# VectorE's chunks of a group one group later on GpSimd's sum: 20 j for ScalarE and 19 j for VectorE, two PSUM banks for the one and three for the other

## The chip, the cores and the metric

The kernel runs on one core of a Trainium2 chip. The metric is the device time of one launch in microseconds (us); lower is better. Five engines work side by side, each with its own instruction stream: TensorE (PE), VectorE (DVE), ScalarE (ACT), GpSimd (POOL) and SyncE (SP, which issues DMAs). They wait for each other on semaphores only.

## The reference

A recommendation model for B = 1024 rows. Each row looks up F = 39 embeddings of D = 16 numbers; three layers of a compressed interaction network work on them, and a small MLP ends it.

```python
e = jnp.stack([tbl_0[ids[:, 0]], ..., tbl_38[ids[:, 38]]], axis=1)     # 1024 x 39 x 16

def _cin_layer(X0, Xi, W, b):                                          # H = 128 rows of W
    Wr = W.reshape(H, F0_, Fi)
    return jnp.einsum('hjk,bjd,bkd->bhd', Wr, X0, Xi) + b[None, :, None]

X0 = embedded_features
Xi = X0
res = []
for W, b in Ws:                                                        # three layers
    Xi = _cin_layer(X0, Xi, W, b)
    res.append(Xi.sum(axis=2))
z = concatenate(res, axis=1)
h = jnp.concatenate([z, dense_ctx], axis=1)
h = jnp.maximum(h @ W_top1 + b_top1, 0.0)
h = jnp.maximum(h @ W_top2 + b_top2, 0.0)
y = h @ W_top3
```

The costly part is the second layer (called layer 1 in the kernel): for every row b and every d, the sum over 39 fields j and 128 channels k of W1[h, j, k] X0[b, j, d] x1[b, k, d].

## The kernel before, in words

**Tiles and groups.** 1024 rows are 8 tiles of 128 rows; a tile is 16 groups of 8 rows. A group's 8 rows by 16 d are 128 columns (b, d), so 128 groups in all. Tile 0 and tile 7 are written out; tiles 1 to 6 are a hardware loop (`Fori`), so every engine jumps back five times.

**Layer 1 of a group.** TensorE computes, for 4 fields j at a time (a chunk: 512 columns, one PSUM bank), Y[(b, d), j, h] = sum over k of x1[k, (b, d)] W1[k, j, h]. In 32-bit precision this takes three passes (`x1_hi` by `w1_hi`, `x1_hi` by `w1_lo`, `x1_lo` by `w1_hi`, L749). Ten chunks make a group (the last but one has 3 j). What is left is x2[(b, d), h] = b1 + sum over j of X0[b, j, d] Y[(b, d), j, h]: each j has its own number per partition, `x_bd[:, i, j]`. This sum is shared between three engines:

- ScalarE takes 6 chunks (24 j; `scale`, L431, one ACTIVATE for a j): it multiplies and writes to SBUF, five chunks into a ring `scaled` of 4 slots, the sixth into `parts`. Its chunks go through 3 PSUM banks (`y_act`).
- GpSimd adds the five ring chunks (`add`, L363, four adds of 128x512 for a group). Between the adds it issues the gathers of later tiles' embeddings (L348, an indirect DMA for a field; 39 for a tile, three in a group, in groups 0 to 4 and 8 to 15).
- VectorE takes 4 chunks (15 j; `multiply_add`, L585 and L587, one instruction for a j) into two accumulators, from 2 PSUM banks (`y_dve`). One group later it merges all partial sums: `merge_chunks` (L596, 512 wide), `merge_halves` (L602, 256), `merge_steps` (L609, 256), `x2_sum` (L616, 128).

**What else hangs on a group.** `g_matmul` (L760) multiplies x2 of group i - 2 by the block-diagonal `x_diag`; it stands on TensorE behind chunk 2 of group i and waits for `x2_sum`. ScalarE copies its bank out (`g_copy`, L414), and at a tile's end layer 2 (L770) and the MLP (L781 to L799) are slipped between the chunks of the next tile's groups 1 to 4. Layer 0 of a pair of groups (L728, seven matmuls of 256 columns) is slipped behind chunks 4, 5, 6, 8, 9 of an even group and 0, 1 of an odd one. VectorE makes its operands four groups ahead (`products`, L545 and L547); `x1_high` on ScalarE (L406) and `x1_low` on VectorE (L566) split its result, `res0_sum` (L558) sums it.

**What sets the order.** Each engine's stream is written out by hand in its `body(t, first, last)`; a wait holds all that stands behind it on that engine. VectorE's row for a group i is: its chunk 0, `products(i + 4)`, chunk 1, `x1_low` (odd i), `merge_chunks(i - 1)`, chunk 2, `merge_halves(i - 1)`, `res0_sum` (odd i), chunk 3, `merge_steps(i - 1)`, `x2_sum(i - 1)`.

The wait on a PSUM bank, and that of `g_matmul`, are these lines:

```python
wait(pe, s_scaled, t, GPT * AC, n + 1 - ACT_BANKS)
wait(pe, s_steps, t, GPT * STEPS, dve_steps(n - 1))
...
wait(pe, s_x2, t, GPT, i + 1)
wait(pe, s_gc, t, GPT, i)
```

## Time and profile before

| | |
|---|---|
| median of 3 runs | 1496.78 us (1495.8 to 1499.98) |
| the profiled execution's own time | 1498.4 us |
| its span, first to last instruction | 1496.6 us |
| mean granted clock of TensorE | 0.993 of full speed |
| busy: PE, DVE, ACT, POOL | 1332.5, 1184.9, 968.5, 1036.6 us |
| DMA queues' packets | 18% of 16 engines' span |
| DVE merges L609 and L616 | 128 each, 515 and 307 ns on average |

The span is 1.8 us shorter than the execution's own time: what lies around it. A busy share says how long an engine had something in hand; matmuls overlap, so PE's busy time is longer than the sum of their start-to-start distances. To see what a group costs, compare the starts of the first matmul of successive groups; to see why one is longer than another, look at the idle time in brackets and the engine named behind the arrow.

### The profile page before, as it was taken

How to read it: one execution, taken by the hardware profiler on the slowest of the kernel's cores; microseconds unless marked ns; L12 is line 12 of the kernel's file. 1: busy time of each engine (PE TensorE's matmuls, PEld its weight loads, DVE VectorE, ACT ScalarE, POOL GpSimd, SP SyncE). 2: the span in 40 equal slices, each digit the busy share in tenths (PEclk: the TensorE clock that was granted, in tenths of full speed). 3: DMA queues.
4: the chain of work that ended last, by engine and by line, in shares of the span. 5: the costliest groups of instructions: out<-in, count | busy, mean ns of one | idle time of the engine just before them, and what ended most of it. 6: DMA issues, size and time to landing. Idle time of an engine off the chain costs nothing.

```text
span 1496.6 us, 27659 instructions
## 1 busy us (share of the span) xinstructions
PE 1332.5 (89%) x6200; PEld 1071.3 (72%) x6200; DVE 1184.9 (79%) x2850; ACT 968.5 (65%) x3345; POOL 1036.6 (69%) x852
## 2 busy tenths in 40 slices
...
DMA packets 100444, 65.47 MB, mean 44 GB/s; under 512 B 70853, under 2 KB 77133, under 8 KB 99589
## 3 DMA queue, kind: packets, MB, share of 16 engines
...
q8 instruction: 64, 1.05, 0.3%
...
## 4 chain that ended last, share of the span: by engine, by line
PE 64%; DVE 17%; issue 13%; POOL 5%; DVEq 1%; DMA 0%; ACT 0%; POOLq 0%
PE y_act L749 23%; PE y_dve L749 15%; PE cin L728 12%; DVE parts L587 7%; PE g_ps L760 5%; PE misc L770 5%; POOL emb L348 4%; DVE parts L602 2%; DVE parts L609 2%; DVE parts L596 2%; PE misc L781 1%; DVE x L616 1%; DVE res L558 1%; DVE x_lo L566 1%; DVEq L89 1%
## 5 line engine op out<-in xcount | busy, mean ns | idle before, releaser
L431 ACT ACTIVATE scaled<-y_act,x_bd 128x128 f32<-128x128 f32 x2560 | 736.5, 387 | 398.2 <-PE y_act L749 381.3
L587 DVE SCALAR_TENSOR_TENSOR parts<-y_dve,x_bd,parts 128x128 f32<-128x128 f32 x1664 | 473.0, 339 | 146.8 <-PE y_dve L749 146.8
L363 POOL TENSOR_TENSOR parts<-parts,scaled 128x512 f32<-128x512 f32 x384 | 508.2, 1323 | 81.7 <-ACT scaled L431 66.2
L348 POOL DMA_INDIRECT emb<-in_tbl,ids_tile x336 | 360.8, 1074 | 72.3 <-issue 36.2
L749 PE MATMUL y_act<-w_hi,x_hi 128*128 128x512 f32 x768 | 387.2, 504 | 16.1 <-issue 8.1
L363 POOL TENSOR_TENSOR parts<-scaled 128x512 f32<-128x512 f32 x128 | 167.4, 1308 | 277.3 <-ACT scaled L431 261.6
L749 PE MATMUL y_act<-w_hi,x_lo 128*128 128x512 f32 x768 | 304.5, 397 | 0.0
L749 PE MATMUL y_act<-w_lo,x_hi 128*128 128x512 f32 x768 | 303.3, 395 | 0.0
L728 PE MATMUL cin<-z,w 117*128 117x256 f32 (+1 forms) x896 | 268.3, 381 | 0.0
L749 PE MATMUL y_dve<-w_hi,x_hi 128*128 128x512 f32 (+1 forms) x512 | 233.0, 455 | 19.7 <-DVE parts L587 19.7
L749 PE MATMUL y_dve<-w_hi,x_lo 128*128 128x512 f32 (+1 forms) x512 | 195.9, 383 | 0.0
L749 PE MATMUL y_dve<-w_lo,x_hi 128*128 128x512 f32 (+1 forms) x512 | 195.6, 382 | 0.0
L728 PEld LDWEIGHTS cin<-z,w 117*128 117x128 f32 (+1 forms) x896 | 170.2, 191 | 34.1 <-issue 0.7
L596 DVE TENSOR_TENSOR parts<-parts 128x512 f32<-128x512 f32 x128 | 185.7, 1451 | 1.1 <-POOL parts L363 1.1
L749 PEld LDWEIGHTS y_act<-w_hi,x_hi 128*128 128x128 f32 x768 | 145.3, 189 | 52.1 <-issue 9.7
L749 PEld LDWEIGHTS y_act<-w_hi,x_lo 128*128 128x128 f32 x768 | 145.3, 189 | 35.0
L749 PEld LDWEIGHTS y_act<-w_lo,x_hi 128*128 128x128 f32 x768 | 146.2, 190 | 30.3 <-issue 0.2
L431 ACT ACTIVATE parts<-y_act,x_bd 128x128 f32<-128x128 f32 x512 | 148.1, 395 | 12.2 <-PE y_act L749 12.0
L760 PE MATMUL g_ps<-x_diag,x 128*128 128x320 f32 x256 | 97.2, 462 | 62.6 <-DVE x L616 62.3
L602 DVE TENSOR_TENSOR parts<-parts 128x256 f32<-128x256 f32 x128 | 142.6, 1114 | 0.0
L749 PEld LDWEIGHTS y_dve<-w_hi,x_hi 128*128 128x128 f32 x512 | 96.6, 189 | 55.3 <-DVE parts L587 36.1
L545 DVE TENSOR_TENSOR z<-x_lay 117x512 f32<-117x512 f32 x128 | 124.8, 975 | 1.7 <-ACT x_lay L234 1.6
...
## 6 DMA issues: line engine op xcount, KB each, us to landing
x_lay<-x_f SPq DMA_DIRECT2D x558, 78.0 KB
...
x_diag<-x_bd SPq DMA_DIRECT2D x256, 9.8 KB
...
```

Of the source, the lines that this page charges most:

```text
L348: nc.gpsimd.indirect_dma_start(out=emb[:, f * D:(f + 1) * D], out_offset=None, in_=tables[f], in_offset=bass.IndirectOffsetOnAxis(ap=ids_t ...
L363: nc.gpsimd.tensor_tensor(out_, a, b, ALU.add).then_inc(s_pool, 1)
L431: ins = nc.scalar.activation(to[:, k * H:(k + 1) * H], y_act[(AC * i + m) % ACT_BANKS][:, k * H:(k + 1) * H], ACT.Copy, scale=x_bd[:, i, j ...
L545: nc.vector.tensor_tensor(to[:, 0:NB, :], lay[:, 0, :].unsqueeze(1).broadcast_to([KR, NB, P]), lay[:, NA:NA + NB, :], ALU.mult)
L587: ins = nc.vector.scalar_tensor_tensor(out=acc, in0=y, scalar=x, in1=b1_rows[:, :] if n == 0 else acc, op0=ALU.mult, op1=ALU.add)
L596: nc.vector.tensor_tensor(parts[:, i % 2, 2:OWN, :], parts[:, i % 2, 2:OWN, :], parts[:, i % 2, OWN:PARTS, :], ALU.add).then_inc(s_merge, 1)
L602: nc.vector.tensor_tensor(parts[:, i % 2, 2:4, :], parts[:, i % 2, 2:4, :], parts[:, i % 2, 4:OWN, :], ALU.add).then_inc(s_merge, 1)
L609: nc.vector.tensor_tensor(parts[:, i % 2, 2:4, :], parts[:, i % 2, 2:4, :], parts[:, i % 2, 0:2, :], ALU.add).then_inc(s_merge, 1)
L728: ins = nc.tensor.matmul(cin0, w0[0:rows, k, :], z[0:rows, pair % 2, k, :], start=(k == 0), stop=(k == KT - 1))
L749: ins = nc.tensor.matmul(bank[:, 0:hi - lo], x[:, i % 4 * P:(i % 4 + 1) * P], w[:, lo:hi], start=(p == 0), stop=(p == 2))
L760: nc.tensor.matmul(g_ps[:, 0:GB * FJ], x2[:, i % 2, :], x_diag[:, q % 2, i % QG, :, :], start=True, stop=True).then_inc(s_g, 1)
L770: ins = nc.tensor.matmul(misc[:, 0:P], w2[:, j, :], g_sb[:, j, :], start=(j == 0), stop=(j == F - 1))
```

## The change

ScalarE now has 5 chunks (j 0 to 19) and VectorE 5 (j 20 to 38, the last with 3 j). ScalarE's all go to the ring, which has 5 slots, and GpSimd adds the five into one slab of 512 columns. VectorE's chunks of a group are computed by TensorE one group later, in the order of `ORDER`, and VectorE adds them onto GpSimd's slab in place, 19 instructions of one form; the first of them waits for GpSimd's last add of that group. The four slabs and the bias, which lies between the slabs of even and odd groups, are summed by one `tensor_reduce`; the four merges and `x2_sum`'s add are gone. ScalarE's chunks have 2 PSUM banks and VectorE's 3. `g_matmul` stands behind position 4 of a group, layer 2 in group 2, the MLP in groups 3 to 5, the second half of `x_bd` in group 6. VectorE's chunks of the very last group follow behind the last tile.

The diff, cut to its core:

```diff
-CHUNKS = -(-F // JC)
-DVE_CHUNKS = [1, 4, 6, 9]
-ACT_CHUNKS = [0, 2, 3, 5, 7, 8]
-DC, AC = len(DVE_CHUNKS), len(ACT_CHUNKS)
-ACT_BANKS = 3
-SLOTS = 4
+AC, DC = 5, 5
+ORDER = [("act", 0), ("act", 1), ("dve", 0), ("act", 2), ("dve", 1),
+         ("act", 3), ("dve", 2), ("act", 4), ("dve", 3), ("dve", 4)]
+ACT_BANKS = 2
+DVE_BANK = [0, 1, 2, 0, 1]
+DVE_FREE = [-1, 0, -2, 1, 2]
+SLOTS = 5
 STEPS = F - AC * JC
-RING = AC - 1
-POOL_STEPS = RING - 1
-OWN = 2 + JC
-PARTS = OWN + JC
-MERGES = 3
+POOL_STEPS = AC - 1
+B1 = JC
+PARTS = 2 * JC + 1
...
-X_BD_PLACES = [11, 5]
+X_BD_PLACES = [11, 6]
...
+        def slabs(i):
+
+            first = i % 2 * (JC + 1)
+            return parts[:, first:first + JC, :]
...
-                    total = parts[:, i % 2, 2:OWN, :].rearrange("p s h -> p (s h)")
+                    total = slabs(i).rearrange("p s h -> p (s h)")
...
-                wait(act, s_yact, t, GPT * AC, PAIR * AC * (pair - 1))
+                wait(act, s_ydve, t, GPT * DC, PAIR * DC * (pair - 1))
...
-                c = ACT_CHUNKS[m]
                 wait(act, s_yact, t, GPT * AC, AC * i + m + 1)
-                if m < RING:
-
-                    q = RING * i + m - SLOTS
-                    n = POOL_STEPS * (q // RING) + max(q % RING - 1, 0) + 1
-                    wait(act, s_pool, t, GPT * POOL_STEPS, n)
-                    to = scaled[:, (RING * i + m) % SLOTS, :]
-                else:
-
-                    wait(act, s_x2, t, GPT, i - 1)
-                    to = parts[:, i % 2, OWN:PARTS, :].rearrange("p s h -> p (s h)")
...
-                        if m == 2:
+                        if m == 2 and i == 2 and not first:
+                            res1_copy(t - 1)
+                            res2_copy(t - 1)
+                        if m == 3:
                             if i > 1:
                                 g_copy(t, i - 2)
                             elif not first:
                                 g_copy(t - 1, GPT - 2 + i)
...
-                bank = y_dve[(DC * i + m) % 2]
-                for k, j in enumerate(chunk_j(DVE_CHUNKS[m])):
-                    n = JC * m + k
-                    acc = parts[:, i % 2, n % 2, :]
-                    y = bank[:, k * H:(k + 1) * H]
-                    x = x_bd[:, i, j:j + 1]
-
-                    wait(dve, s_steps, t, GPT * STEPS, STEPS * i + n - 1)
-                    if n == 0:
-
-                        wait(dve, s_x2, t, GPT, i - 1)
-                    if n == 1:
-                        ins = nc.vector.tensor_scalar(acc, y, x, None, ALU.mult)
-                    else:
-                        ins = nc.vector.scalar_tensor_tensor(out=acc, in0=y, scalar=x,
-                                                             in1=b1_rows[:, :] if n == 0 else acc,
-                                                             op0=ALU.mult, op1=ALU.add)
-                    ins.then_inc(s_steps, 1)
-
-            def merge_chunks(t, i):
-
-                wait(dve, s_scaled, t, GPT * AC, AC * (i + 1))
-                wait(dve, s_pool, t, GPT * POOL_STEPS, POOL_STEPS * (i + 1))
-                nc.vector.tensor_tensor(parts[:, i % 2, 2:OWN, :], parts[:, i % 2, 2:OWN, :],
-                                        parts[:, i % 2, OWN:PARTS, :], ALU.add).then_inc(s_merge, 1)
-
-            def merge_halves(t, i):
-
-                wait(dve, s_merge, t, GPT * MERGES, MERGES * i + 1)
-                nc.vector.tensor_tensor(parts[:, i % 2, 2:4, :], parts[:, i % 2, 2:4, :],
-                                        parts[:, i % 2, 4:OWN, :], ALU.add).then_inc(s_merge, 1)
-
-            def merge_steps(t, i):
-
-                wait(dve, s_merge, t, GPT * MERGES, MERGES * i + 2)
+                if m == 0:
+                    if i % (GPT // 2) == 0:
+                        wait(dve, s_xbd, t, 2, 1 + i // (GPT // 2))
+
+                    wait(dve, s_pool, t, GPT * POOL_STEPS, POOL_STEPS * (i + 1))
+                bank = y_dve[DVE_BANK[m]]
+                for k, j in enumerate(dve_j(m)):
+                    acc = slabs(i)[:, k, :]
+                    if m > 0:
+                        wait(dve, s_steps, t, GPT * STEPS, STEPS * i + JC * (m - 1) + k + 1)
+                    nc.vector.scalar_tensor_tensor(out=acc, in0=bank[:, k * H:(k + 1) * H], scalar=x_bd[:, i, j:j + 1],
+                                                   in1=acc, op0=ALU.mult, op1=ALU.add).then_inc(s_steps, 1)
+
+            def x2_sum(t, i):
+
                 wait(dve, s_steps, t, GPT * STEPS, STEPS * (i + 1))
-                nc.vector.tensor_tensor(parts[:, i % 2, 2:4, :], parts[:, i % 2, 2:4, :],
-                                        parts[:, i % 2, 0:2, :], ALU.add).then_inc(s_merge, 1)
-
-            def x2_sum(t, i):
-
-                wait(dve, s_merge, t, GPT * MERGES, MERGES * i + 3)
                 wait(dve, s_g, t, GPT, i - 1)
-                nc.vector.tensor_tensor(x2[:, i % 2, :], parts[:, i % 2, 2, :], parts[:, i % 2, 3, :],
-                                        ALU.add).then_inc(s_x2, 1)
+                first = i % 2 * JC
+                nc.vector.tensor_reduce(x2[:, i % 2, :], parts[:, first:first + JC + 1, :].rearrange("p s h -> p h s"),
+                                        AX_X, ALU.add).then_inc(s_x2, 1)
...
-                    if i % (GPT // 2) == 0:
-                        wait(dve, s_xbd, t, 2, 1 + i // (GPT // 2))
-                    multiply_add(t, i, 0)
+                    if before:
+                        multiply_add(*before, 0)
...
+                    if before:
+                        multiply_add(*before, 1)
...
-                        merge_chunks(*before)
-                    multiply_add(t, i, 2)
-                    if before:
-                        merge_halves(*before)
+                        multiply_add(*before, 2)
...
-                    multiply_add(t, i, 3)
                     if before:
-                        merge_steps(*before)
-                    if before:
+                        multiply_add(*before, 3)
+                        multiply_add(*before, 4)
                         x2_sum(*before)
...
-            merge_chunks(TILES - 1, GPT - 1)
-            merge_halves(TILES - 1, GPT - 1)
-            merge_steps(TILES - 1, GPT - 1)
+            for m in range(DC):
+                multiply_add(TILES - 1, GPT - 1, m)
...
-            def layer1_chunk(t, i, c):
-
-                if c == 0:
-                    wait(pe, s_x1lo, t, PPT, i // PAIR + 1)
-                if c in ACT_CHUNKS:
-                    n = AC * i + ACT_CHUNKS.index(c)
-                    bank, ready = y_act[n % ACT_BANKS], s_yact
-
-                    wait(pe, s_scaled, t, GPT * AC, n + 1 - ACT_BANKS)
-                else:
-                    n = DC * i + DVE_CHUNKS.index(c)
-                    bank, ready = y_dve[n % 2], s_ydve
-
-                    wait(pe, s_steps, t, GPT * STEPS, dve_steps(n - 1))
-                lo, hi = chunk_j(c)[0] * H, (chunk_j(c)[-1] + 1) * H
+            def three_passes(bank, i, js):
+
+                lo, hi = js[0] * H, (js[-1] + 1) * H
                 for p, (x, w) in enumerate(((x1_hi, w1_hi), (x1_hi, w1_lo), (x1_lo, w1_hi))):
                     ins = nc.tensor.matmul(bank[:, 0:hi - lo], x[:, i % 4 * P:(i % 4 + 1) * P], w[:, lo:hi],
                                            start=(p == 0), stop=(p == 2))
-                ins.then_inc(ready, 1)
+                return ins
+
+            def act_chunk(t, i, m):
+                if m == 0:
+                    wait(pe, s_x1lo, t, PPT, i // PAIR + 1)
+                n = AC * i + m
+
+                wait(pe, s_scaled, t, GPT * AC, n + 1 - ACT_BANKS)
+                three_passes(y_act[n % ACT_BANKS], i, act_j(m)).then_inc(s_yact, 1)
+
+            def dve_chunk(t, i, m):
+
+                wait(pe, s_steps, t, GPT * STEPS, dve_steps(DC * i + DVE_FREE[m]))
+                three_passes(y_dve[DVE_BANK[m]], i, dve_j(m)).then_inc(s_ydve, 1)
...
-                    for c in range(CHUNKS):
+                    before = (t, i - 1) if i > 0 else None if first else (t - 1, GPT - 1)
+                    for c, (to, m) in enumerate(ORDER):
...
-                        layer1_chunk(t, i, c)
+                        if to == "act":
+                            act_chunk(t, i, m)
+                        elif before:
+                            dve_chunk(*before, m)
...
-                        if c == 2:
+                        if c == 4:
...
-                            if i == 1 and c >= 6:
-                                layer2(t - 1, range(10 * (c - 6), min(10 * (c - 6) + 10, F)))
-                            if i == 2 and c in (4, 5, 6, 8):
+                            if i == 2 and c < 4:
+                                layer2(t - 1, range(10 * c, min(10 * c + 10, F)))
+                            if i == 3 and c in (4, 5, 6, 8):
                                 top1(t - 1, (4, 5, 6, 8).index(c))
-                            if i == 3 and c in (5, 6):
-                                top2(t - 1, c - 5)
-                            if i == 4 and c == 5:
+                            if i == 4 and c in (2, 3):
+                                top2(t - 1, c - 2)
+                            if i == 5 and c == 5:
                                 top3(t - 1)
...
-            g_matmul(TILES - 1, GPT - 2)
+            for m in range(DC):
+                dve_chunk(TILES - 1, GPT - 1, m)
+                if m == 1:
+                    g_matmul(TILES - 1, GPT - 2)
```

First place: VectorE, one even group in tile 0. `parts` holds the partial sums, `y_dve` VectorE's PSUM banks, `x` in the last row is x2. Before:

```order
L587 SCALAR_TENSOR_TENSOR parts<-y_dve,x_bd,b_rows 128x128
L585 TENSOR_SCALAR parts<-y_dve,x_bd 128x128
L587 SCALAR_TENSOR_TENSOR parts<-y_dve,x_bd,parts 128x128 x2
L545 TENSOR_TENSOR z<-x_lay 117x4x128
L547 TENSOR_TENSOR z<-x_lay 117x3x128
L587 SCALAR_TENSOR_TENSOR parts<-y_dve,x_bd,parts 128x128 x4
L596 TENSOR_TENSOR parts<-parts 128x512
L587 SCALAR_TENSOR_TENSOR parts<-y_dve,x_bd,parts 128x128 x4
L602 TENSOR_TENSOR parts<-parts 128x256
L587 SCALAR_TENSOR_TENSOR parts<-y_dve,x_bd,parts 128x128 x3
L609 TENSOR_TENSOR parts<-parts 128x256
L616 TENSOR_TENSOR x<-parts 128x128
```

The same stretch of VectorE's stream now (lines of the changed kernel):

```order
L583 SCALAR_TENSOR_TENSOR parts<-y_dve,x_bd,parts 128x128 x4
L545 TENSOR_TENSOR z<-x_lay 117x4x128
L547 TENSOR_TENSOR z<-x_lay 117x3x128
L583 SCALAR_TENSOR_TENSOR parts<-y_dve,x_bd,parts 128x128 x15
L591 TENSOR_REDUCE x<-parts 128x128
```

The four adds L596, L602, L609 and L616 are gone, 15 instructions on PSUM have become 19, and all 19 are of the group before.

Second place: TensorE at the turn from an odd to an even group, with the semaphores that an instruction waits for in brackets. Before, from the even group's first chunk on:

```order
L749 MATMUL y_act<-w_hi,x_hi 128x512 [waits scaled,x1_lo_made]
L749 MATMUL y_act<-w_lo,x_hi 128x512
L749 MATMUL y_act<-w_hi,x_lo 128x512
L749 MATMUL y_dve<-w_hi,x_hi 128x512 [waits dve_steps]
L749 MATMUL y_dve<-w_lo,x_hi 128x512
L749 MATMUL y_dve<-w_hi,x_lo 128x512
L749 MATMUL y_act<-w_hi,x_hi 128x512 [waits scaled]
L749 MATMUL y_act<-w_lo,x_hi 128x512
L749 MATMUL y_act<-w_hi,x_lo 128x512
L760 MATMUL g_ps<-x_diag,x 128x320 [waits x_diag_loaded_odd,g_written,x2_made]
```

Now, from the even group's third chunk on (two chunks for ScalarE stand ahead of it):

```order
L707 MATMUL y_dve<-w_hi,x_hi 128x512 [waits dve_steps]
L707 MATMUL y_dve<-w_lo,x_hi 128x512
L707 MATMUL y_dve<-w_hi,x_lo 128x512
L707 MATMUL y_act<-w_hi,x_hi 128x512 [waits scaled]
L707 MATMUL y_act<-w_lo,x_hi 128x512
L707 MATMUL y_act<-w_hi,x_lo 128x512
L707 MATMUL y_dve<-w_hi,x_hi 128x512 [waits dve_steps]
L707 MATMUL y_dve<-w_lo,x_hi 128x512
L707 MATMUL y_dve<-w_hi,x_lo 128x512
L698 MATMUL cin<-z,w 128x256 [waits res0_made,x1_lo_made,z_made]
L731 MATMUL g_ps<-x_diag,x 128x320 [waits x_diag_loaded_odd,g_written,x2_made]
```

The matmul on x2 has moved from behind the third chunk to behind the fifth, and the fourth chunk, for ScalarE, is the third one through ScalarE's two banks.

## Rows read from the trace of the kernel before

**Rows 1.** Waits: engine, line, waited for: us in total, times, longest.

```profile
POOL parts L363 <- ACT scaled L431: 327.8, 178, 8.6
PE g_ps L760 <- DVE x L616: 62.3, 51, 3.2
PE y_dve L749 <- DVE parts L587: 19.7, 25, 1.8
```

**Rows 2.** Timeline, first matmul of groups 6 to 15 of tile 3, then tile 4.

```profile
673.72 0.39 PE L749 MATMUL y_act<-w_hi,x_hi 128*128 128x512 f32 x1
683.37 0.58 PE L749 MATMUL y_act<-w_hi,x_hi 128*128 128x512 f32 x1
691.78 0.39 PE L749 MATMUL y_act<-w_hi,x_hi 128*128 128x512 f32 x1
701.97 0.58 PE L749 MATMUL y_act<-w_hi,x_hi 128*128 128x512 f32 x1
710.38 0.39 PE L749 MATMUL y_act<-w_hi,x_hi 128*128 128x512 f32 x1
722.61 0.58 PE L749 MATMUL y_act<-w_hi,x_hi 128*128 128x512 f32 x1
731.84 0.39 PE L749 MATMUL y_act<-w_hi,x_hi 128*128 128x512 f32 x1
743.21 0.58 PE L749 MATMUL y_act<-w_hi,x_hi 128*128 128x512 f32 x1
751.62 0.39 PE L749 MATMUL y_act<-w_hi,x_hi 128*128 128x512 f32 x1
763.80 0.58 PE L749 MATMUL y_act<-w_hi,x_hi 128*128 128x512 f32 x1
774.71 0.79 PE L749 MATMUL y_act<-w_hi,x_hi 128*128 128x512 f32 x1 [2.33 <-issue]
```

**Rows 3.** Timeline, first matmul of tile 1 and of tile 7.

```profile
243.72 0.39 PE L749 MATMUL y_act<-w_hi,x_hi 128*128 128x512 f32 x1
1300.55 0.39 PE L749 MATMUL y_act<-w_hi,x_hi 128*128 128x512 f32 x1
```

**Rows 4.** Groups by line: count | busy us, mean ns | idle before, releaser.

```profile
L587 DVE SCALAR_TENSOR_TENSOR parts<-y_dve,x_bd,parts 128x128 f32<-128x128 f32 x1664 | 473.0, 339 | 146.8 <-PE y_dve L749 146.8
L596 DVE TENSOR_TENSOR parts<-parts 128x512 f32<-128x512 f32 x128 | 185.7, 1451 | 1.1 <-POOL parts L363 1.1
L602 DVE TENSOR_TENSOR parts<-parts 128x256 f32<-128x256 f32 x128 | 142.6, 1114 | 0.0
L545 DVE TENSOR_TENSOR z<-x_lay 117x512 f32<-117x512 f32 x128 | 124.8, 975 | 1.7 <-ACT x_lay L234 1.6
L547 DVE TENSOR_TENSOR z<-x_lay 117x384 f32<-117x384 f32 x128 | 82.6, 645 | 0.0
L558 DVE TENSOR_REDUCE res<-cin 128x16 f32<-128x256 f32 x64 | 26.3, 412 | 0.2
L414 ACT COPY g_sb<-g_ps 128x320 f32<-128x320 f32 x128 | 98.9, 773 | 4.8 <-PE g_ps L760 4.8
```

**Rows 5.** Timeline, start of tile 0 on TensorE, ScalarE and GpSimd.

```profile
81.68 0.47 PE L749 MATMUL y_act<-w_hi,x_hi 128*128 128x512 f32 x1 [1.23 <-issue]
82.73 1.14 ACT L431 ACTIVATE scaled<-y_act,x_bd 128x128 f32<-128x128 f32 x4 [2.88 <-PE y_act L749]
93.59 1.27 POOL L363 TENSOR_TENSOR parts<-scaled 128x512 f32<-128x512 f32 x1
98.70 2.74 POOL L363 TENSOR_TENSOR parts<-parts,scaled 128x512 f32<-128x512 f32 x2
102.57 1.29 POOL L363 TENSOR_TENSOR parts<-scaled 128x512 f32<-128x512 f32 x1
```

**Rows 6.** Timeline, VectorE: one chunk's four instructions in tile 3.

```profile
769.17 1.13 DVE L587 SCALAR_TENSOR_TENSOR parts<-y_dve,x_bd,parts 128x128 f32<-128x128 f32 x4 [0.79 <-PE y_dve L749]
```

**Rows 7.** Timeline, SyncE's queue: the next tile's first layout, in tile 3.

```profile
692.97 14.33 SPq L279 DMA_DIRECT2D x_lay<-x_f  x18
```

46 lines of the change are left out of this document (23 added, 23 removed).

## The prediction, made before the changed kernel was run

> **What bounds the kernel now.** The table of the page came first: TensorE is busy for 1332.5 of 1496.6 us, the most of all engines, and VectorE for 1184.9. Then the waits: TensorE stands 62.3 us for x2 (51 times) and 19.7 us for VectorE's PSUM banks (25 times), 82.0 us in 76 waits [rows 1]; GpSimd's 327.8 us of waiting for ScalarE are idle time of an engine that is fed slower than it works [rows 1]. Then the starts of successive groups. Groups 6 and 7 of tile 3 take 9.65 and 8.41 us, groups 9 and 13 again 8.41, but groups 8, 10, 12 and 14, even ones with the same matmuls as group 6, take 10.19, 12.23, 11.37 and 12.18 [rows 2]: 0.54 + 2.58 + 1.72 + 2.53 = 7.4 us in one tile that are no matmuls. So the kernel is TensorE's stream plus its waits for VectorE. A clean pair of groups is 9.65 + 8.41 = 18.06 us, 9.03 for a group; an ordinary tile takes (1300.55 - 243.72) / 6 = 176.1 us [rows 3], 11.0 for a group with all that is slipped in.
>
> Prices on TensorE: an even group has five matmuls of layer 0, an odd one two, so one is (9.65 - 8.41) / 3 = 0.41 us; `g_matmul`, 320 columns instead of 256, is some 0.52 (estimate); what is left of an odd group, 8.41 - 0.82 - 0.52, is 9.75 chunks of 0.725 us.
>
> **VectorE's work.** Why is x2 late? VectorE's four merges cost 1.45 and 1.11 [rows 4] and 0.52 and 0.31 us (the table): 3.39 us in each group, three of them ahead of `x2_sum`, in the same row as the chunks that TensorE's banks wait for. They go. A chunk's four instructions take 1.13 us, one 0.339 [rows 4, 6], so a further one costs (1.13 - 0.34) / 3 = 0.264; 19 instead of 15 are 5.0 instead of 4.0 us. The products stay at 0.98 + 0.65 [rows 4]; `x1_low` and `res0_sum`, in odd groups, are some 0.4 a group (0.41 is measured for the second [rows 4], the first estimated alike). New is a `tensor_reduce` of 640 numbers, read at steps of 512 bytes. The trace has none. The contiguous one reads 256 in 0.41 us: by count 1.03; ScalarE's copy that writes at 512-byte steps takes 0.77 for 320: by count 1.55 [rows 4]; below a 128-wide add, 0.31, it cannot be, as it reads five times as much. I take 1.0, from the only reduce there is. VectorE: before 4.0 + 1.6 + 0.4 + 3.4 = 9.4 us a group, now 5.0 + 1.6 + 0.4 + 1.0 = 8.0, against 9.03 of TensorE. It is no longer the tighter engine.
>
> L602 and L609 are the same add of 256, yet take 1.11 [rows 4] and 0.52 us: something holds the first one. The Trainium skill (SBUF — State Buffer, "Who interferes with whom") says that a VectorE instruction with two SBUF inputs is held by a GpSimd one that reads SBUF, and that one with a single SBUF input and `tensor_reduce` are not; by that the merges' excess goes for good and the reduce is never held. Were the reduce held like L602 (0.6 us more), VectorE would stand at 8.6, still under 9.03.
>
> **TensorE.** Its matmuls are the same in number and size, so this part of the sum is zero. What moves is what it waits for, position by position:
> - `g_matmul(i - 2)` stands behind position 4, 5 x 0.725 = 3.6 us into group i. The last chunk of group i - 2 leaves TensorE at the end of group i - 1; three instructions and the reduce later, some 2 us into group i, x2 is there. The 62.3 us go, with 1.6 us to spare.
> - VectorE's chunks 3 and 4 need the banks of chunks 0 and 1, computed six positions (4.3 us) earlier, with 1.13 us of adding each: the 19.7 us go, as long as chunk 0's adding is not late. It now waits for GpSimd's last add. ScalarE's last chunk stands at position 7; with 1.14 us for its scaling, GpSimd's add of 1.3 [rows 5] ends about 2 us into the next group, when TensorE has just finished chunk 0 (position 2, 2.2 us). Behind that wait stand products, `x1_low` and the other chunks; chunk 3's bank is needed 5 us later and `x1_low` at the end of an odd group, so it can be 2 us late for nothing.
> - ScalarE's third chunk of a group (position 3) needs the bank of its first. ScalarE starts 1.05 us after TensorE starts a chunk and takes 1.14 [rows 5]: 2.19 us, against 3 x 0.725 = 2.18 in an even group; in an odd one two matmuls of layer 0 lie between. So an even group loses between 0 and 0.4 us with the restart; I take 0.2, 8 times a tile: 1.6.
>
> **GpSimd.** Same four adds and three gathers: its first group takes 102.57 - 93.59 = 8.98 us, 98.70 + 2.74 - 93.59 = 7.85 to the last add [rows 5]. That is just TensorE's 9.03, and only 13 groups of 16 have gathers; ScalarE's ring has a fifth slot. 0.5 us a tile for what it is late.
>
> **SyncE.** `x_bd`'s second half comes a group later, and with it, in SyncE's order, the store, the x_diag loads and the next tile's layouts. The layout issued at 692.97 ends at 707.3 [rows 7]; group 12 needs it, at 731.84 [rows 2]: 24.5 us, two and a half groups of slack, one is used. Zero.
>
> **The first tile.** GpSimd's gathers keep it until 93.59 in both kernels [rows 5]; after that VectorE's chunk 0 of group k waits for the add that ends at 93.59 + 8.98 k + 7.85, for group 4 at 137.4, and frees its bank 1.13 later, 138.5. TensorE needs it in group 5 at position 8, 8 x 0.725 + 0.82 + 0.52 = 7.1 us in: group 5 starts at 131.4. Six odd and five even groups remain, 98.7 us, with 0.8 for the transposes in group 11 (9.23 against 8.41 [rows 2]) and five times 0.2: tile 1 starts at 231.9, 11.8 us before today's 243.72 [rows 3]. I take 11.
>
> **The sum.** 82.0 us of waits over 8 tiles are some 10 a tile (7.4 of it seen above). Tiles 1 to 6: 10 - 1.6 - 0.5 = 7.9 each, 47. Tile 7 has no gathers and short waits: 4. Tile 0: 11. At the end the last group's five chunks come behind everything else, 4.75 x 0.725 = 3.4 us, that group 0 saved where GpSimd hid it: minus 3. The jump of the loop (2.33 us for TensorE [rows 2]) stays. Together 59 us: 1498.4 - 59 = 1439 for the profiled execution; it stood 1.6 above the median, so 1438.
>
> **Rivals.**
> - ScalarE's two banks are the new wait. If ScalarE is 0.3 us later than I have it (its copy of `g_ps` and `x1_high` stand in the same row), position 3 of an even group loses 0.5 instead of 0.2, and position 1, which needs the bank of ScalarE's last chunk and has nothing to spare after an odd group, 0.3: 0.6 for a pair, 64 x 0.6 = 38 us, 1476. For it: no slack in the account. Against: ScalarE has 4 instructions less.
> - GpSimd sets the pace: where groups with gathers run back to back (8 to 15, 0, 1) at 9.25 instead of 9.03, a tile is 2.2 us longer, 7 x 2.2 = 15: 1453.
> - Slower: the reduce. At 4.4 us instead of 1.0, VectorE's group is 11.4 us against today's 11.0, 128 x 0.4 = 51 us: 1548. It decides from 3.9 us on (7.0 + 3.9 against 11.0), 6 ns a number; both rows above are under 2.5. The Trainium skill (SBUF — State Buffer, "Door 1: The DMA port swizzle") says that an access which crosses to a new 16-byte line pays a penalty, as each of these does; the row that bears on it is L414's [rows 4], and it pays far less.
> - The waits come back one place on (VectorE behind GpSimd behind x2: 7.85 + 8.0 us for two groups, against 18.06, so 2.2 us of slack): nothing gained, 1497.
>
> **How the numbers follow.** Forecast 0.63 (1412 to 1462: 12.8 us less if position 3 costs nothing, some 13 more if the waits leave fully, 23 the other way if a third of the gain stays out); ScalarE 0.13; GpSimd 0.11; reduce 0.07; nothing gained 0.06. The range reaches to the first rival, 1476; about 0.15 lies outside. A measurement of this kernel can tell 0.3%, 4.5 us, from no change: faster 0.63 + 0.13 + 0.11 = 0.87, same 0.05, slower 0.08.
>
> **What would show it.** Even groups without extras at 9.6 to 9.9 us throughout; TensorE's wait for x2 gone from the list of waits, but for the tail; a wait of TensorE for ScalarE's scaling at position 3 of even groups, of 0.1 to 0.2 us; the reduce at about 1.0 us; tile 1 starting near 232. Wrong would be a reduce over 2 us, ScalarE waits of 0.5 us in many groups, or VectorE standing for GpSimd for more than 2 us in a row of groups.

## The result, and the profile after

The changed kernel takes 1425.62 us (median of 4 runs, 1422.84 to 1426.87) against 1497.95 of the kernel before beside it: a ratio of 0.9515, 95% interval 0.9494 to 0.9536. The forecast was 1438 with a range from 1412 to 1476. The profiled execution has a span of 1424.2 us, 72.4 less than the 1496.6 of before, at a mean granted clock of 0.986.

TensorE's list of waits is the first view to read, beside [rows 1] (us in total, times, longest; `issue` is time in which the engine waited for nothing that the profile shows, here mostly the loop's jump):

```profile
PE y_act L707 <- ACT scaled L430: 13.8, 3, 11.6
PE y_act L707 <- issue: 13.1, 6, 2.8
PE y_dve L707 <- DVE parts L583: 12.8, 16, 2.3
PE g_ps L731 <- DVE x L591: 3.6, 2, 3.3
```

The wait of `g_matmul` for x2 has fallen from 62.3 us in 51 waits to 3.6 in two, both in the tail. The wait for VectorE's banks has only gone from 19.7 to 12.8. New is one wait of 11.6 us for ScalarE, in group 1 of tile 0; the start of the program is told below.

The starts of groups 6 to 15 of tile 3, and those of tiles 1 and 7, answer to [rows 2, 3] (timeline, first matmul of each: start, us, engine, line):

```profile
638.13 0.39 PE L707 MATMUL y_act<-w_hi,x_hi 128*128 128x512 f32 x1
648.45 0.58 PE L707 MATMUL y_act<-w_hi,x_hi 128*128 128x512 f32 x1
656.86 0.39 PE L707 MATMUL y_act<-w_hi,x_hi 128*128 128x512 f32 x1
666.35 0.58 PE L707 MATMUL y_act<-w_hi,x_hi 128*128 128x512 f32 x1
675.11 0.39 PE L707 MATMUL y_act<-w_hi,x_hi 128*128 128x512 f32 x1
685.31 0.58 PE L707 MATMUL y_act<-w_hi,x_hi 128*128 128x512 f32 x1
694.53 0.39 PE L707 MATMUL y_act<-w_hi,x_hi 128*128 128x512 f32 x1
704.03 0.58 PE L707 MATMUL y_act<-w_hi,x_hi 128*128 128x512 f32 x1
712.44 0.39 PE L707 MATMUL y_act<-w_hi,x_hi 128*128 128x512 f32 x1
721.96 0.58 PE L707 MATMUL y_act<-w_hi,x_hi 128*128 128x512 f32 x1
...
234.34 0.39 PE L707 MATMUL y_act<-w_hi,x_hi 128*128 128x512 f32 x1
1229.11 0.39 PE L707 MATMUL y_act<-w_hi,x_hi 128*128 128x512 f32 x1
```

Groups 8, 12 and 14 take 9.49, 9.50 and 9.52 us where they took 10.19, 11.37 and 12.18. Group 10 falls from 12.23 to 10.20 only. Group 6 now holds the transposes that stood in group 5, so its 10.32 is 9.50 and 0.82. Odd groups stay at 8.41, but for group 9 (8.76) and group 11 with its transposes (9.22). An ordinary tile takes (1229.11 - 234.34) / 6 = 165.8 us, 10.35 less than 176.1.

The 72.4 us, by the starts of the tiles: tile 0 and what comes before it 9.4, tiles 1 to 6 62.1, tile 7 with the tail 0.9.

VectorE's groups by line (count | busy us, mean ns | idle before, releaser), beside [rows 4]:

```profile
L583 DVE SCALAR_TENSOR_TENSOR parts<-y_dve,x_bd,parts 128x128 f32<-128x128 f32 x2432 | 669.4, 341 | 226.5 <-PE y_dve L707 209.4 <-issue 8.8 <-POOL parts L368 7.4
L591 DVE TENSOR_REDUCE x<-parts 128x128 f32<-128x640 f32 x128 | 166.5, 1301 | 12.3
L545 DVE TENSOR_TENSOR z<-x_lay 117x512 f32<-117x512 f32 x128 | 134.7, 1052 | 5.8 <-issue 4.9 <-ACT x_lay L234 0.8
```

The reduce takes 1.30 us, and of its 128 instances none is under 1.23 or over 1.33. VectorE is busy for 1095.7 us, 8.56 a group with all that it does, before 1184.9 or 9.26.

### The profile page after: what moved, and what is told of

Same layout as the page of the kernel before. It is cut to its first block, busy times and chain, and to the rows that moved or that the text cites. A ratio compares the mean times of both kernels' runs of the same rounds, so it can differ in the third digit from the quotient of the medians.

```text
span 1424.2 us, 26645 instructions
## 1 busy us (share of the span) xinstructions
PE 1314.9 (92%) x6200; PEld 1071.8 (75%) x6200; DVE 1095.7 (77%) x2978; ACT 844.2 (59%) x2833; POOL 1019.1 (72%) x852
## 3 DMA queue, kind: packets, MB, share of 16 engines
q8 instruction: 64, 1.05, 0.3%
HBM read 14.04 MB, written 2.24 MB: 11 GB/s over the span
## 4 chain that ended last, share of the span: by engine, by line
PE 75%; POOL 8%; issue 5%; DVE 5%; SPq 2%; DMA 2%; ACT 1%; DVEq 0%; POOLq 0%; ACTq 0%
PE y_act L707 26%; PE y_dve L707 24%; PE cin L698 12%; POOL emb L353 6%; PE misc L741 5%; PE g_ps L731 4%; DVE parts L583 3%; POOL parts L368 2%; DMA ids_tile<-in_ids 2%; SPq L292 2%; PE misc L752 2%; ACT scaled L430 1%; PE misc L762 1%; PE misc L754 1%; PE misc L677 1%
## 5 line engine op out<-in xcount | busy, mean ns | idle before, releaser
L583 DVE SCALAR_TENSOR_TENSOR parts<-y_dve,x_bd,parts 128x128 f32<-128x128 f32 x2432 | 669.4, 341 | 226.5 <-PE y_dve L707 209.4
L707 PE MATMUL y_act<-w_hi,x_hi 128*128 128x512 f32 x640 | 326.8, 511 | 26.9 <-ACT scaled L430 13.8
L707 PE MATMUL y_dve<-w_hi,x_hi 128*128 128x512 f32 (+1 forms) x640 | 288.8, 451 | 13.2 <-DVE parts L583 12.8
L707 PE MATMUL y_act<-w_hi,x_lo 128*128 128x512 f32 x640 | 254.7, 398 | 0.0
L707 PE MATMUL y_dve<-w_lo,x_hi 128*128 128x512 f32 (+1 forms) x640 | 247.5, 387 | 0.0
L707 PE MATMUL y_dve<-w_hi,x_lo 128*128 128x512 f32 (+1 forms) x640 | 245.9, 384 | 0.0
L591 DVE TENSOR_REDUCE x<-parts 128x128 f32<-128x640 f32 x128 | 166.5, 1301 | 12.3
L707 PEld LDWEIGHTS y_act<-w_hi,x_hi 128*128 128x128 f32 x640 | 120.9, 189 | 66.9 <-ACT scaled L430 26.5
L707 PEld LDWEIGHTS y_dve<-w_hi,x_hi 128*128 128x128 f32 x640 | 121.3, 190 | 52.1 <-DVE parts L583 26.5
L707 PEld LDWEIGHTS y_dve<-w_lo,x_hi 128*128 128x128 f32 x640 | 121.8, 190 | 22.6
L707 PEld LDWEIGHTS y_dve<-w_hi,x_lo 128*128 128x128 f32 x640 | 121.0, 189 | 23.2
L419 ACT COPY g_sb<-g_ps 128x320 f32<-128x320 f32 x128 | 96.3, 753 | 9.5 <-PE g_ps L731 9.5
```

What stands on the lines that cost most here:

```text
L419: nc.scalar.copy(g_sb[:, :, GB * i:GB * i + GB].rearrange("k j b -> k b j"), g_ps[:, 0:GB * FJ].rearrange("k (b j) -> k b j", b=GB)).then_ ...
L583: nc.vector.scalar_tensor_tensor(out=acc, in0=bank[:, k * H:(k + 1) * H], scalar=x_bd[:, i, j:j + 1], in1=acc, op0=ALU.mult, op1=ALU.add). ...
L591: nc.vector.tensor_reduce(x2[:, i % 2, :], parts[:, first:first + JC + 1, :].rearrange("p s h -> p h s"), AX_X, ALU.add).then_inc(s_x2, 1)
L707: ins = nc.tensor.matmul(bank[:, 0:hi - lo], x[:, i % 4 * P:(i % 4 + 1) * P], w[:, lo:hi], start=(p == 0), stop=(p == 2))
```

## How x2 meets TensorE, before and after

The forecast had x2 there some 2 us into the group. In group 8 of tile 3 it comes later than it came before. Before, this group starts at 691.78 (timeline: the last addition to x2 on VectorE, and TensorE's matmuls around it):

```profile
693.70 0.40 PE L749 MATMUL y_act<-w_hi,x_lo 128*128 128x512 f32 x1
694.62 0.81 PE L760 MATMUL g_ps<-x_diag,x 128*128 128x320 f32 x2 [0.52 <-DVE x L616]
...
694.27 0.29 DVE L616 TENSOR_TENSOR x<-parts 128x128 f32<-128x128 f32 x1
```

x2 ends at 694.56, 2.78 us into the group, and TensorE, which could have gone on at 693.94, stands until 694.62. After, in the same group, which starts at 656.86:

```profile
658.99 1.30 DVE L591 TENSOR_REDUCE x<-parts 128x128 f32<-128x640 f32 x1
...
658.74 0.39 PE L707 MATMUL y_dve<-w_hi,x_lo 128*128 128x512 f32 x1
659.02 0.50 PE L707 MATMUL y_act<-w_hi,x_hi 128*128 128x512 f32 x1
659.36 0.40 PE L707 MATMUL y_act<-w_lo,x_hi 128*128 128x512 f32 x1
...
660.53 0.59 PE L698 MATMUL cin<-z,w 117*128 117x256 f32 x2
660.96 0.70 PE L731 MATMUL g_ps<-x_diag,x 128*128 128x320 f32 x2
```

x2 ends at 660.29, 3.43 us into the group, which is later than before; but TensorE asks for it only at 4.10. Over tile 3, x2 ends 2.3 to 2.4 us into the odd groups and 2.6 to 4.3 into the even ones; before it was 1.6 to 2.7 and 2.2 to 4.8 in groups 3 to 15. So VectorE does deliver earlier in some even groups (3.09 and 3.45 in groups 12 and 14, before 3.96 and 4.78) and later in others (3.09 and 3.43 in groups 6 and 8, before 2.24 and 2.78). But in every even group x2 still ends behind 2.18 us, where position 2 ends and TensorE asked before. What removed the wait in group 8 is when TensorE asks, not when VectorE delivers. That left two theories for the experiments: P, the place of `g_matmul`, and V, VectorE's work.

The second thing in these rows is the wait at position 3 that the prediction spoke of: the matmul at 659.02 starts 0.28 behind its forerunner and the next one 0.34 behind it, where 0.235 is the rule: some 0.15 us for ScalarE's bank. It is too short for the list of waits.

## Experiments

**The new places alone.** The kernel before, with its chunks, merges and banks; `g_matmul`, layer 2, the MLP, ScalarE's copies and the second half of `x_bd` placed as in the change.

```diff
-                        if c == 2:
+                        if c == 4:
                             if i > 1:
                                 g_matmul(t, i - 2)
...
-                            if i == 1 and c >= 6:
-                                layer2(t - 1, range(10 * (c - 6), min(10 * (c - 6) + 10, F)))
+                            if i == 2 and c < 4:
+                                layer2(t - 1, range(10 * c, min(10 * c + 10, F)))
```

> The kernel before, with its chunks, merges and banks, but with the new places alone: g_matmul behind position 4 instead of 2, layer 2 and the MLP one group later, ScalarE's copies with them. Theory P (what counted is that g_matmul asks for x2 two positions later): in before x2 ends 1.6 to 4.8 us into the group in which TensorE asks for it at 2.2 us; asked for at 4.1 us, only the groups 10 and 14, with x2 at 4.76 and 4.78, still wait 0.7 us each. Of the 72 us some 50 to 65 come with this edit: 1435 to 1450 us. Theory V (what counted is VectorE's work, 9.4 us a group before and 8.0 in the forecast): VectorE stays at its 9.4, the waits come back at its PSUM banks or at x2, and no more than a third of the gain comes: 1472 to 1497 us.

Measured: 1456.86 us, ratio 0.9712 [0.9686, 0.9738]: 42.5 us gained, under P's 50 to 65 and far over V's third. The list of waits tells why:

```profile
PE y_dve L749 <- DVE parts L587: 26.5, 36, 1.5
PE g_ps L760 <- DVE x L616: 6.9, 4, 2.8
```

The wait for x2 is nearly all gone, 62.3 to 6.9, as P says. But VectorE's banks now cost 26.5 instead of 19.7: the even groups 10, 12 and 14 take 11.23, 10.34 and 11.1 us in most tiles, though 6 and 8, at 10.15 and 9.37, are as short as they can be. Neither range holds it; both theories hold a part.

**`g_matmul` early.** The changed kernel with this one matmul back behind position 2.

```diff
-                        if c == 4:
+                        if c == 2:
                             if i > 1:
                                 g_matmul(t, i - 2)
```

> The changed kernel with one edit, g_matmul back behind position 2. Theory P: x2 ends 2.6 to 4.3 us into even groups and 2.4 into odd ones; TensorE asks at 2.2 us in even groups and at 3.0 in odd ones (two matmuls of layer 0 stand ahead), so every even group waits, 0.4 to 2.1 us, 8.7 us in a tile, 69 us in all, less 10 for the wait for ScalarE's bank at position 3 that is then hidden: 1484 us, the whole gain lost. Theory V, and the recorded prediction with its x2 at 2 us into the group: no wait comes, 1425 us, at most 1435.

Measured: 1473.30 us, ratio 0.9814 [0.9786, 0.9842]: 47.7 us of the gain lost again. V's 1425 falls; P is right in kind and 11 us too dear. Waits and timeline of group 8 of tile 3 (start 680.27):

```profile
PE g_ps L731 <- DVE x L591: 54.1, 57, 3.3
```

```profile
682.12 0.40 PE L707 MATMUL y_dve<-w_hi,x_lo 128*128 128x512 f32 x1
683.69 0.54 PE L731 MATMUL g_ps<-x_diag,x 128*128 128x320 f32 x1 [1.17 <-DVE x L591]
...
682.39 1.24 DVE L591 TENSOR_REDUCE x<-parts 128x128 f32<-128x640 f32 x1
```

x2 ends at 683.63, 3.36 us into the group, as in the changed kernel, and TensorE stands for it from 682.36. So even with one merge instead of four, x2 asked for at position 2 is late in every even group but group 2, where layer 2 stands ahead of `g_matmul` (10.77 us in group 8 and 10.79 in group 14 of tile 3, where odd groups stay at 8.41). The places gain 42.5 us by themselves. With `g_matmul` alone put back the change still gains 1499.41 - 1473.30 = 26.1, together 68.6 of the change's 72.3, which agrees within the width of the intervals. The split is not a clean one: layer 2, the MLP and `x_bd` have their new places in both runs, and no run prices those by themselves.

**A lighter VectorE.** What is the second part? The kernel with the new places, without two of VectorE's four merges, so that its output lacks part of the sum.

```diff
-MERGES = 3
+MERGES = 1
...
-                    if before:
-                        merge_chunks(*before)
...
-                    if before:
-                        merge_halves(*before)
```

> The kernel of the run on the new places alone, with two of VectorE's four merges left out, so the output lacks part of the sum; VectorE has 2.2 us a group less. Theory V2 (the 31 us that the places alone leave are VectorE's work in groups 8 to 15, where TensorE takes 8.9 us a group and VectorE 9.2): groups 10, 12, 14 and 15 fall to 9.35 and 8.41 and the group lengths to the matmuls' own: 1415 to 1430 us. Rival O (the 31 us belong to the order of the chunks and VectorE's two banks): 1445 us or more.

Measured: 1414.71 us, ratio 0.9442 [0.9417, 0.9468]. That is just under V2's range and far from the rival's 1445: with the old order of chunks and only two banks for VectorE, less work on VectorE gives back more than all that the places alone left, and of the 26.5 us for VectorE's banks TensorE's list has this left:

```profile
PE y_dve L744 <- DVE parts L587: 0.5, 1, 0.5
```

VectorE is busy for 1017.8 us here, 8.0 a group, and for 1178.8, 9.2, in the run with the places alone; TensorE's clean groups, 9.35 and 8.41, are 8.88 on average. This dose, 1.26 us a group, is about twice that of the change, whose 8.56 lies much nearer to 8.88. So the run shows that VectorE's work was enough to cause the second part, not that the change's lighter VectorE removes it alone; the next run bears on that.

**The bank split undone.** Three banks for ScalarE's chunks, two for VectorE's, in the changed kernel.

```diff
-ACT_BANKS = 2
-DVE_BANK = [0, 1, 2, 0, 1]
-DVE_FREE = [-1, 0, -2, 1, 2]
+ACT_BANKS = 3
+ACT_BANK = [0, 1, 2, 0, 1]
+ACT_FREE = [-1, 0, -2, 1, 2]
...
-                wait(pe, s_steps, t, GPT * STEPS, dve_steps(DC * i + DVE_FREE[m]))
-                three_passes(y_dve[DVE_BANK[m]], i, dve_j(m)).then_inc(s_ydve, 1)
+                wait(pe, s_steps, t, GPT * STEPS, dve_steps(DC * i + m - 1))
+                three_passes(y_dve[(DC * i + m) % 2], i, dve_j(m)).then_inc(s_ydve, 1)
```

> The changed kernel with the split of the PSUM banks undone: three for ScalarE's chunks, two for VectorE's. Theory B (the third bank for VectorE is needed): in odd groups VectorE ends its chunk 1 at 8.1 us and chunk 2 at 9.5 us, after products and x1_low, while TensorE wants those two banks at 6.9 and 7.6 us: 1.2 to 1.9 us lost in an odd group, 64 of them, 77 to 120 us, less 10 us for ScalarE's waits at position 3, which go: 1490 to 1535 us. Rival S (TensorE's lag only moves the same idle time, as VectorE is 77% busy): below 1440 us, and the wait for ScalarE at position 3, 0.16 us in an even group, is gone.

Measured: 1450.85 us, ratio 0.9662 [0.9631, 0.9693], 25.2 us over the change. Theory B named the right place, odd groups, and priced it two to three and a half times too dear; S falls. The timeline of TensorE in group 9 of tile 3 (start 677.13), at positions 8 and 9:

```profile
684.09 0.39 PE L707 MATMUL y_act<-w_hi,x_lo 128*128 128x512 f32 x1
684.84 0.51 PE L707 MATMUL y_dve<-w_hi,x_hi 128*128 128x512 f32 x1 [0.36 <-DVE parts L583]
...
686.27 0.44 PE L707 MATMUL y_dve<-w_hi,x_hi 128*128 128x384 f32 x1 [0.46 <-DVE parts L583]
```

Both of VectorE's last chunks wait there (the one of 384 columns has the last 3 j; it is the last chunk of a group in the kernel before too). In most odd groups it is less, 8.96 us instead of 8.41, while even groups are 9.35 instead of 9.50: ScalarE's 0.15 comes back with the third bank. 64 x (0.55 - 0.15) = 26 us. The expectation took VectorE's times from a kernel in which TensorE does not lag; where it lags, VectorE probably starts its next group earlier beside it, which was not tried. So the third bank is worth 35 us (estimate, 64 x 0.55) on VectorE's side, for 10 us on ScalarE's. It also corrects the reading of the run before: with VectorE's work as light as in the change, 1090.2 us busy, but two banks for it, the time is 1450.85, only 6 us under the places alone. Most of the second part of the gain therefore hangs on the third bank. Whether that bank would have done as much with the old merges on VectorE was not tried.

**The reduce in order.** The same 640 numbers, read as they lie.

```diff
-parts[:, first:first + JC + 1, :].rearrange("p s h -> p h s"),
+parts[:, first:first + JC + 1, :].rearrange("p s h -> p (s h)").rearrange("p (h s) -> p h s", s=JC + 1),
```

> The changed kernel with the tensor_reduce reading the same 640 numbers in the order in which they lie, five neighbours to a sum, instead of five that lie 512 bytes apart; the sums are of other numbers, so the output is not the reference's. Theory of the stride (steps of 512 bytes cost extra): the reduce falls from 1.30 us to 0.9 to 1.05, the rate by count of the contiguous one over 256 numbers. Theory of the fixed rate (a number costs the same wherever it lies): it stays at 1.25 to 1.33. Either way the whole stays within 5 us of 1425, since VectorE's reduce ends 0.6 to 1.8 us before TensorE asks for x2.

Measured: 1418.22 us in a single execution. The group of the reduce by line:

```profile
L591 DVE TENSOR_REDUCE x<-parts 128x128 f32<-128x640 f32 x128 | 105.0, 820 | 12.3
```

0.82 us against 1.30: the steps of 512 bytes cost 0.48 us, 2.03 ns a number instead of 1.28, so the theory of the fixed rate falls; the stride theory's 0.9 to 1.05 was a little dear. The whole is 7 us shorter, not within 5: in the trace group 9 of each tile falls from 8.76 to 8.42 (its wait for VectorE's bank is gone), and from group 15 of tile 7 to the end it is 40.3 us instead of 44.0. TensorE's waits for x2 explain 0.7 of these 3.7 (2.9 instead of 3.6). Nearly all the rest is TensorE's clock and not the reduce: behind the last `g_matmul` the mean granted clock was 0.93 here and 0.76 in the changed kernel, and the 78 matmuls of layer 2 took 10.48 us and 11.65, the 16 of the MLP's second layer 2.05 and 3.16. The Trainium skill (SBUF — State Buffer, "Door 1: The DMA port swizzle") says that each access which crosses to a new 16-byte line pays a penalty. The two reduces agree, and give it a size for this instruction: 0.75 ns a number. With it a number costs 2.03 ns, far from the 6 ns at which the prediction's slow rival would have decided.

**Layer 0 in pairs.** The clean even group is 9.50 now and was 9.65 in the prediction. Does a change between kinds of matmul cost something, which `g_matmul` behind a layer-0 matmul saves?

```diff
-L0_PLACES = [(0, 4), (0, 5), (0, 6), (0, 8), (0, 9), (1, 0), (1, 1)]
+L0_PLACES = [(0, 4), (0, 4), (0, 6), (0, 6), (0, 9), (1, 1), (1, 1)]
```

> The changed kernel with layer 0's matmuls set in pairs on TensorE: behind positions 4, 4, 6, 6 and 9 of even groups and 1, 1 of odd ones instead of 4, 5, 6, 8, 9 and 0, 1, so with three changes of matmul kind fewer in a pair of groups. Theory Q (a matmul of layer 0 costs its 0.43 us wherever it stands; the clean even group fell from 9.65 to 9.50 because 0.31 us of waiting for x2 went and 0.15 us of waiting for ScalarE's bank came): groups stay at 9.5 and 8.4, 1425 us within 4. Rival K (each change of kind costs TensorE 0.24 us, and g_matmul behind a layer-0 matmul saved one): even and odd groups fall together by 0.7 us, 64 times: 1379 us.

Measured: 1430.99 us, ratio 0.9544 [0.9522, 0.9567]; rival K's 1379 falls. Even groups stay at 9.43 to 9.51 and odd ones at 8.44. The timeline of TensorE in group 8 of tile 3:

```profile
662.48 1.03 PE L698 MATMUL cin<-z,w 117*128 117x256 f32 x4
663.34 0.70 PE L731 MATMUL g_ps<-x_diag,x 128*128 128x320 f32 x2
663.64 0.63 PE L707 MATMUL y_act<-w_hi,x_hi 128*128 128x512 f32 x1
664.12 0.40 PE L707 MATMUL y_act<-w_lo,x_hi 128*128 128x512 f32 x1
```

From the pair to `g_matmul` it is 0.86 us, 0.43 a matmul; a single one costs 0.43 too (660.53 to 660.96 in the changed kernel). `g_matmul` costs (663.64 - 663.34) + (664.12 - 663.64) - 0.235 = 0.54, as it does alone. There is nothing to save in the order. The 9.65 of the kernel before held 0.31 us of waiting for x2, in waits too short for the list. The 5 us over the change are outside theory Q's 4, though the intervals overlap; the trace has group 9 at 9.1 to 10.6 in the loop's tiles, where it was 8.76, and VectorE's first chunk waits there 1.1 to 2.7 us for GpSimd's last add.

**The other order, the banks in turn.** What is still left to gain? VectorE's second chunk takes position 3 and ScalarE's third position 4, and VectorE's banks go round over the groups.

```diff
-ORDER = [("act", 0), ("act", 1), ("dve", 0), ("act", 2), ("dve", 1),
+ORDER = [("act", 0), ("act", 1), ("dve", 0), ("dve", 1), ("act", 2),
...
-                bank = y_dve[DVE_BANK[m]]
+                bank = y_dve[(DC * i + m) % 3]
...
-                wait(pe, s_steps, t, GPT * STEPS, dve_steps(DC * i + DVE_FREE[m]))
-                three_passes(y_dve[DVE_BANK[m]], i, dve_j(m)).then_inc(s_ydve, 1)
+                wait(pe, s_steps, t, GPT * STEPS, dve_steps(DC * i + (DVE_FREE[m] if i == 0 else m - 2)))
+                three_passes(y_dve[(DC * i + m) % 3], i, dve_j(m)).then_inc(s_ydve, 1)
```

> The changed kernel with ScalarE's third chunk at position 4 instead of 3 (VectorE's second takes its place), and VectorE's three banks taken in turn over the groups of a tile, so that nearly each chunk has the bank of the third chunk before it. Theory B2 (what is left of waits is 0.15 us for ScalarE's bank in each even group, and 0.35 to 0.7 for VectorE's in groups 9 and 10 and 1.7 in group 0 of a tile): even groups fall from 9.50 to 9.35, groups 9 and 10 to 8.41 and 9.8: 64 x 0.15 = 10 and 8 x 0.7 = 6 us, 1409 to 1416 us. Rival W (VectorE is at its limit, 8.6 us of work a group, and what one wait gives back the next takes): 1422 us or more.

Measured: 1417.16 us, ratio 0.9447 [0.9428, 0.9466], 8.5 us under the change and 1 us outside B2. Even groups without extras are 9.35, but for group 10. The same spot as above, positions 3 and 4 of group 8 of tile 3:

```profile
653.70 0.39 PE L706 MATMUL y_dve<-w_hi,x_lo 128*128 128x512 f32 x1
653.93 0.39 PE L706 MATMUL y_dve<-w_hi,x_hi 128*128 128x512 f32 x1
...
654.40 0.40 PE L706 MATMUL y_dve<-w_hi,x_lo 128*128 128x512 f32 x1
654.63 0.39 PE L706 MATMUL y_act<-w_hi,x_hi 128*128 128x512 f32 x1
654.87 0.40 PE L706 MATMUL y_act<-w_lo,x_hi 128*128 128x512 f32 x1
```

Every step is 0.23 or 0.24: the 0.15 is gone, which shows that it was ScalarE's bank. The other half of B2 came only in part: group 10 falls to 9.92 instead of 9.8, group 9 stays at 8.9; the step on SyncE below tells what else holds them.

**The start.** In the changed kernel, TensorE stands 11.55 us in group 1 of tile 0, because GpSimd issues gathers until it comes to its first add. How long it stands depends on when it comes to its loop: at 75.06 us here, at 80.8 and 80.7 in the two runs before, whose start is the same and where the longest such wait is 3.5 and 3.1 us. Timeline:

```profile
92.75 0.94 POOL L353 DMA_INDIRECT emb<-in_tbl,ids_tile  x1 [0.30 <-issue]
93.81 1.27 POOL L368 TENSOR_TENSOR parts<-scaled 128x512 f32<-128x512 f32 x1
...
96.36 0.79 PE L707 MATMUL y_act<-w_hi,x_hi 128*128 128x512 f32 x1 [11.55 <-ACT scaled L430]
```

Nine of these gathers, of tile 1, go into tile 0's groups 5 to 7:

```diff
                             if i < (F - EARLY) // 3:
                                 gather(t + 1, [EARLY + 3 * i + n])
+                            if first and 0 <= i - 5 < 3:
+                                gather(t + 1, [EARLY - 9 + 3 * (i - 5) + n])
...
-            gather(1, range(EARLY))
+            gather(1, range(EARLY - 9))
```

> The changed kernel with nine of the 24 gathers of tile 1 that GpSimd issues ahead of tile 0 moved into groups 5 to 7 of tile 0, which have none. Theory G (the 11.6 us for which TensorE stands in group 1 of tile 0 are GpSimd's prologue, 1.04 us a gather): GpSimd's first add comes 9.3 us earlier, the 25 us of group 1 become some 16, a little is lost in groups 5 to 7: 1416 to 1419 us. Rival T (tile 0 is set by what GpSimd does in all, and gives it back in groups 5 to 8, where layouts of tile 1 wait for the gathers): 1423 to 1428 us.

Measured: 1421.26 us, ratio 0.9482 [0.9462, 0.9502], between the two theories. Group 1 falls from 25.0 to 9.6 us, as G says, and group 9 rises from 8.4 to 15.0, which is T's way; TensorE's loop also begins 3.8 us later here, 78.85 against 75.06. In GpSimd's timeline the cause of group 9 stands by name:

```profile
161.62 1.28 POOL L368 TENSOR_TENSOR parts<-scaled 128x512 f32<-128x512 f32 x1 [7.00 <-DMA ids_tile<-in_ids]
```

The ids of tile 2 are loaded only behind the last gather of tile 1, and GpSimd asks for them at the start of group 8. So the last experiment moves six gathers, into groups 5 and 6, on top of the other order:

```diff
+                            if first and 0 <= i - 5 < 2:
+                                gather(t + 1, [EARLY - 6 + 3 * (i - 5) + n])
...
-            gather(1, range(EARLY))
+            gather(1, range(EARLY - 6))
```

> The kernel of the run with the other order and the banks in turn, and six gathers of tile 1 (not nine) moved from ahead of tile 0 into its groups 5 and 6. Theory G2 (in the run with nine, GpSimd then stood at the start of group 8 for the ids of tile 2, since they are loaded only behind the last gather of tile 1; with the last gather a group earlier they are there in time): the start comes 6 x 1.25 = 7.5 us earlier and nothing is given back: 1417 - 7 = 1410 us, between 1407 and 1413. Rival T2 (what GpSimd is spared at the start it gives back in groups 5 to 9): 1415 us or more.

Measured: 1410.70 us, ratio 0.9406 [0.9378, 0.9435]: as G2 has it, and 1% under the changed kernel. It beats both kernels. Group 1 of tile 0 takes 9.8 us, and groups 8 and 9, 9.58 and 8.41, give nothing back.

## The prediction, step by step

- **The waits that go, 82 us.** Of the right size, from the wrong sum. The list counts from the modelled end of a matmul; by the starts alone (what `g_matmul` and the gap ahead of it take over 0.30 and 0.235 us, or 0.43 behind layer 0) x2 cost some 80 us before and costs some 7 now, most of it in tile 7. VectorE's banks were to go with their 19.7, but 12.8 are left. Tiles 1 to 6 had 54.1 us of the waits for x2, 9.0 a tile.
- **Why x2 waits no more.** Here a step failed: "some 2 us into group i, x2 is there ... with 1.6 us to spare". In even groups it is there at 2.6 to 4.3 us, in group 8 with 0.67 to spare. The step let VectorE begin the last chunk as soon as TensorE leaves it, but in an even group two chunks are then still to be added. It did no harm, since `g_matmul` comes late enough; two positions earlier it would have cost 48 us, and the prediction's account would not have seen it.
- **VectorE, 8.0 us a group.** 8.56. The reduce was mis-sized, 1.0 for 1.30, inside its bounds of 0.31 and 1.55; ScalarE's strided copy [rows 4], which gave 1.55, was as near as VectorE's own reduce. The products are slower, 1.05 and 0.70 for 0.98 and 0.65. The verdict, under TensorE's pace, holds, but by 0.3 us and not by 1.0, and it is not enough by itself: with the same work and two banks, odd groups lost 0.55 us. The Trainium skill (SBUF — State Buffer, "Who interferes with whom") has `tensor_reduce` not held by GpSimd; 128 of them between 1.23 and 1.33 us, beside a GpSimd that is 72% busy, agree. Of an instruction with a single SBUF input the same section says so only outside VectorE's 2-port modes, a condition that the prediction left out and that changes nothing in its sum.
- **ScalarE's two banks, 0.2 us at position 3 of even groups.** 0.15 by rows, and shown twice: by the third bank and by the other order. 9.6 us instead of 12.8.
- **The clean even group, 9.65 us.** 9.35 is its true length, and 9.50 with ScalarE's 0.15; 0.31 us of x2 were hidden in it. A group that no listed wait touches need not be free of waits.
- **GpSimd, 0.5 us a tile.** Its pace does not show: groups 12 to 14, with three gathers each, run at 9.50, 8.41 and 9.52. But VectorE does stand for it once in each tile of the loop, from another cause, the next step.
- **SyncE, zero.** This step failed too. No wait of TensorE for layouts or diagonals is in the list, but the prediction checked only the layouts' slack. In the same row of SyncE, behind the x_diag loads that wait for `x_bd`'s second half, stands the load of the ids that GpSimd needs for its gathers from group 8 on. Before, it was issued 0.65 us ahead of group 7; now it is issued 0.59 us into group 8. Timeline, before and then after, tile 3:

```profile
682.72 3.08 SPq L249 DMA_DIRECT2D ids_tile<-in_ids  x1
...
657.45 3.08 SPq L254 DMA_DIRECT2D ids_tile<-in_ids  x1
662.45 1.28 POOL L368 TENSOR_TENSOR parts<-scaled 128x512 f32<-128x512 f32 x1 [3.79 <-DMA ids_tile<-in_ids]
669.98 1.13 DVE L583 SCALAR_TENSOR_TENSOR parts<-y_dve,x_bd,parts 128x128 f32<-128x128 f32 x4 [1.22 <-POOL parts L368]
677.28 0.50 PE L707 MATMUL y_dve<-w_hi,x_hi 128*128 128x512 f32 x1 [0.60 <-DVE parts L583]
```

  GpSimd waits 3.8 us for the ids in each of tiles 1 to 6, VectorE then 1.2 to 1.3 us for GpSimd, and TensorE for VectorE's bank in group 10. Before there was no such wait for ids. Group 9 is 0.35 us over 8.41 and group 10 0.70 over 9.50, some 1 us a tile and 6 in all; what share of it the ids have is open, since no run puts `x_bd` back by itself, and with the faster reduce group 10 still takes 10.1.
- **The sum for an ordinary tile, 10 - 1.6 - 0.5 = 7.9.** 10.35. By starts, waits for x2 give 8.8 and ScalarE -1.2, which leaves 2.75. TensorE's list for tiles 1 to 6 has the waits for VectorE's banks fall from 17.1 to 5.9 us, 1.9 a tile, with what the ids cost already taken off; the last 0.9 is open. Six times the 2.45 is 14.7 us, more than the 12.4 by which the forecast was too high; tile 0 takes 1.6 of it back.
- **Tile 0, 11 us.** 9.4; tile 1 starts at 234.34, not 231.9. TensorE came to the loop 6.6 us earlier than before (75.06 against 81.68 [rows 5]) and lost it, and more, at GpSimd's first add, which begins at 93.81, as before. **Tile 7 and the tail, 4 - 3.** 0.9 in sum, but of larger parts: groups 0 to 14 gain 6.8, and from group 15 on 5.9 are lost. Of the 5.9, 2.4 lie behind the start of layer 2, where the mean granted clock was lower than before (0.76 against 0.87, each behind the last `g_matmul`; layer 2's 78 matmuls took 11.65 us instead of 10.71). That the two terms together come out at the forecast 1 is luck.
- **The rivals.** ScalarE's banks and GpSimd's pace did not come, the reduce was a third of the 3.9 us at which it would decide. "The waits come back one place on" came true only in part, in the 12.8 us, and more so in the 26.5 us of the run with the places alone, which left VectorE its old work. Of the signs named ahead, the wait at position 3 and x2's end in the list came as said and tile 1 started 2 us late; even groups stood at 9.5 and not at 9.6 to 9.9, group 10 at 10.2, and the reduce took 1.30 instead of about 1.0.
